# Slot tables of their own for the first and the last two graphs of a 16-graph pipeline

## The edit

Three further pairs of tables are added, for graph 0 (FIRST), graph 14 (NEXT) and graph 15 (LAST). Every place that looked up a step's slot now looks it up in the table of the graph that it works on. Graphs 1 to 13 keep the old tables. No instruction, wait or buffer is added, removed or changed; SP's program, which uses no slots, is the same. The tables are cut here to the steps that are spoken of.

```diff
+FIRST_SLOT = dict(SLOT,
...
+    stats3=70, rstd3=38, shift3=70, relu3=69, turn3=80, hT3=76, qk=80, v=99, vcopy3=95, turnM0=40, splitM0=24,
...
+FIRST_STEPS = dict(STEPS,
+    max=(6, 6, 8, 13, 15, 21, 38, 39, 42, 42, 45, 46, 47, 50, 53, 55),
+    take=(2, 5, 5, 5, 8, 11, 14, 21, 32, 33, 41, 43, 51, 52, 54, 57),
...
+    probs=(51, 55, 57, 67, 70, 71, 74, 77, 78, 82, 96, 97, 99, 99, 99, 99),
...
+NEXT_SLOT = dict(SLOT,
...
+    convsplit=21, emb=21, msg=44, parts=24, turnE=40, copyE=43, nmpT=57, xconv=88, xrelu=78, grur=110,
+    gater=113, gruz=97, gatez=101, gruh=122, gateh=123, grun=121, nin=102, nact=127, new=111, back=139, x4=166)
+NEXT_STEPS = dict(STEPS,
...
+    conv2=(37, 38, 38, 39, 40, 40, 41, 42, 43, 44, 58, 59, 60, 61, 67, 72, 73),
+    dist=(41, 43),
...
+    nmp=(48, 49, 49, 54))
+LAST_SLOT = dict(SLOT,
...
+    splitM0=25, turnM1=62, splitM1=69, outcopy0=76, outcopy1=99, outT=0, norm=1, turnY=29, yT=25, proj=37,
...
+    parts=124, turnE=42, copyE=54, nmpT=75, xconv=143, xrelu=73, grur=105, gater=98, gruz=105, gruh=106,
+    gateh=112, grun=131, nin=155, nact=159, new=155, back=194, x4=161)
+LAST_STEPS = dict(STEPS,
...
+    conv2=(39, 39, 39, 40, 40, 43, 43, 44, 46, 47, 49, 50, 55, 57, 59, 59, 62),
+    dist=(44, 49),
...
+    nmp=(60, 71, 78, 83))
+
+def slot_of(graph, step):
+
+    table = FIRST_SLOT if graph.c == 0 else LAST_SLOT if graph.c == B - 1 else NEXT_SLOT if graph.c == B - 2 else SLOT
+    return table[step]
+
+def due(slot, step, graph):
+
+    table = FIRST_STEPS if graph.c == 0 else LAST_STEPS if graph.c == B - 1 else NEXT_STEPS if graph.c == B - 2 else STEPS
+    return [k for k, at in enumerate(table[step]) if at == slot]
...
-                        for k in due(slot, "take"):
+                        for k in due(slot, "take", att):
...
-                        if at == SLOT["x3"]:
+                        if at == slot_of(tail, "x3"):
```

More of the change, by code:

```diff
@@ L72 @@
 )
-def due(slot, step):
-    return [k for k, at in enumerate(STEPS[step]) if at == slot]
+FIRST_SLOT = dict(SLOT,
+    tsplit=45, tlow=41, nmplow=96, xlow=111, stats0=99, rstd0=43, shift0=99, relu0=97, turn0=32, hT0=12, seq=32,
+    seqcopy=43, gcn=48, neg=53, x1=48, degpow=29, degrs=69, stats1=50, rstd1=0, shift1=55, relu1=60, stats2=68,
+    rstd2=0, scale2=24, turn2=71, xnT=63, uv=72, vcopy=64, uscale=66, softin=70, soft=66, x2=70, x2b=74,
+    stats3=70, rstd3=38, shift3=70, relu3=69, turn3=80, hT3=76, qk=80, v=99, vcopy3=95, turnM0=40, splitM0=24,
+    turnM1=71, splitM1=67, outcopy0=85, outcopy1=99, outT=1, yT=23, proj=11, x3=1, stats4=2, rstd4=3, shift4=6,
+    turn4=30, conv1=37, conv1relu=49, emb=14, msg=59, parts=20, copyE=52, nmpT=65, xconv=93, gater=104,
+    gatez=111, gateh=114, grun=104, nact=122, back=123)
@@ new lines @@
+FIRST_STEPS = dict(STEPS,
+    max=(6, 6, 8, 13, 15, 21, 38, 39, 42, 42, 45, 46, 47, 50, 53, 55),
+    take=(2, 5, 5, 5, 8, 11, 14, 21, 32, 33, 41, 43, 51, 52, 54, 57),
+    scores=(45, 46, 51, 52, 56, 71, 72, 72, 74, 76, 83, 88, 91, 94, 97, 99),
+    exp=(55, 58, 61, 65, 66, 66, 70, 70, 74, 77, 79, 81, 82, 86, 88, 88),
+    probs=(51, 55, 57, 67, 70, 71, 74, 77, 78, 82, 96, 97, 99, 99, 99, 99),
+    use=(57, 70, 70, 72, 76, 84, 85, 89, 94, 96, 99, 99, 99, 99, 99, 99),
+    qpart=(78, 81, 88),
+    kpart=(79, 86, 99),
+    qrest=(93, 94),
+    krest=(93, 97),
+    agg=(32, 32, 33, 33),
+    lap=(79, 79, 80, 80),
+    colsum=(2, 7, 17, 22),
+    conv2=(38, 39, 39, 40, 40, 40, 40, 41, 42, 43, 47, 60, 61, 66, 71, 72, 86),
+    near=(52, 54),
+    mask=(36, 46, 51, 55),
+    nmp=(57, 58, 58, 59))
@@ new lines @@
+NEXT_STEPS = dict(STEPS,
+    max=(0, 2, 4, 7, 15, 28, 32, 40, 42, 43, 45, 46, 47, 49, 53, 57),
+    take=(0, 0, 1, 2, 4, 5, 12, 14, 33, 40, 43, 44, 46, 48, 51, 52),
+    scores=(46, 50, 51, 52, 55, 61, 71, 72, 73, 79, 81, 87, 88, 92, 96, 97),
+    exp=(56, 58, 61, 65, 65, 70, 70, 71, 73, 75, 78, 80, 82, 85, 87, 94),
+    probs=(49, 50, 56, 56, 77, 80, 80, 82, 87, 87, 87, 93, 99, 99, 99, 99),
+    use=(68, 68, 69, 71, 79, 80, 81, 82, 92, 93, 94, 94, 96, 96, 99, 99),
+    qpart=(74, 77, 81),
+    qrest=(78, 86),
+    krest=(78, 91),
+    agg=(20, 24, 24, 25),
+    colsum=(31, 37, 38, 38),
+    conv2=(37, 38, 38, 39, 40, 40, 41, 42, 43, 44, 58, 59, 60, 61, 67, 72, 73),
+    dist=(41, 43),
+    near=(43, 44),
+    mask=(150, 153, 172, 173),
+    nmp=(48, 49, 49, 54))
@@ new lines @@
+LAST_STEPS = dict(STEPS,
+    max=(0, 1, 4, 13, 25, 27, 35, 37, 41, 43, 44, 45, 46, 47, 54, 58),
+    take=(0, 0, 1, 2, 8, 19, 21, 24, 29, 36, 36, 36, 37, 51, 66, 68),
+    scores=(45, 46, 47, 52, 56, 60, 69, 72, 73, 75, 77, 84, 87, 87, 95, 97),
+    exp=(53, 54, 55, 56, 61, 61, 64, 64, 68, 68, 72, 76, 78, 78, 95, 99),
+    probs=(40, 61, 62, 67, 72, 75, 77, 80, 80, 81, 94, 98, 98, 99, 99, 99),
+    use=(63, 67, 69, 69, 76, 81, 83, 86, 89, 90, 91, 94, 95, 95, 99, 99),
+    qpart=(73, 74, 79),
+    kpart=(73, 77, 85),
+    qrest=(74, 82),
+    krest=(80, 86),
+    agg=(23, 23, 25, 29),
+    colsum=(34, 39, 40, 40),
+    conv2=(39, 39, 39, 40, 40, 43, 43, 44, 46, 47, 49, 50, 55, 57, 59, 59, 62),
+    dist=(44, 49),
+    near=(54, 56),
+    mask=(157, 159, 167, 169),
+    nmp=(60, 71, 78, 83))
@@ L535, in iteration @@
                         set_late_constants()
-                    if head and slot == SLOT["rstd0"]:
+                    if head and slot == slot_of(head, "rstd0"):
                         inverse_root(f_var, f_mom, f_rstd, s_fmom, s_fvar, s_frstd, head.count(4, 1),
@@ L563, in iteration @@
                     for tail, at in placed(newest_tail, late, slot):
-                        if at == SLOT["rstd4"]:
+                        if at == slot_of(tail, "rstd4"):
                             inverse_root(t_var, t_mom, t_rstd, s_tmom, s_tvar, s_trstd, tail.count(1, 1),
                                          s_th, tail.count(1))
-                        if at == SLOT["tlow"]:
+                        if at == slot_of(tail, "tlow"):
                             pool.wait_ge(s_tsp, tail.count(1, 1))
@@ L570, in iteration @@
                                                ).then_inc(s_tl, 1)
-                        if at == SLOT["nmplow"]:
+                        if at == slot_of(tail, "nmplow"):
                             pool.wait_ge(s_nmp, tail.count(1, 1))
@@ L574, in iteration @@
                                                ).then_inc(s_nl, 1)
-                        if at == SLOT["xlow"]:
+                        if at == slot_of(tail, "xlow"):
                             pool.wait_ge(s_xc, tail.count(1, 1))
@@ L578, in iteration @@
                                                conv_h[:, PAD:PAD + N].bitcast(F32), ALU.subtract).then_inc(s_xl, 1)
-                        for t in due(at, "mask"):
+                        for t in due(at, "mask", tail):
                             pool.wait_ge(s_mask, tail.count(16, 16))
@@ L777, in iteration @@
                                               conv_h[:, PAD:PAD + N].bitcast(F32), ALU.subtract).then_inc(s_cl, 1)
-                        if at == SLOT["emb"]:
+                        if at == slot_of(tail, "emb"):
                             dve.wait_ge(s_embp, tail.count(1, 1))
@@ L783, in iteration @@
                                               ALU.add).then_inc(s_emb, 1)
-                        if at == SLOT["parts"]:
+                        if at == slot_of(tail, "parts"):
                             dve.wait_ge(s_emb, tail.count(1, 1))
@@ L820, in iteration @@
                             dve.tensor_copy(sq[:, :], nsq[:, :]).then_inc(s_sc, 1)
-                        if at == SLOT["xconv"]:
+                        if at == slot_of(tail, "xconv"):
                             dve.wait_ge(s_c2, tail.count(1, 1))
@@ L825, in iteration @@
                                                      in1=t_hT[:, :], op0=ALU.mult, op1=ALU.add).then_inc(s_cs, 1)
-                        if at == SLOT["nin"]:
+                        if at == slot_of(tail, "nin"):
                             dve.wait_ge(s_hn, tail.count(1, 1))
@@ L834, in iteration @@
                             dve.tensor_tensor(h_n[:, :], p_conv[:, :], h_n[:, :], ALU.add).then_inc(s_ni, 1)
-                        if at == SLOT["new"]:
+                        if at == slot_of(tail, "new"):
                             dve.wait_ge(s_n, tail.count(1, 1))
@@ L844, in iteration @@
                                                      op0=ALU.mult, op1=ALU.add).then_inc(s_new, 1)
-                        if at == SLOT["x4"]:
+                        if at == slot_of(tail, "x4"):
                             dve.wait_ge(s_nb, tail.count(1, 1))
@@ L877, in iteration @@
                     if att:
-                        for k in due(slot, "exp"):
+                        for k in due(slot, "exp", att):
                             exps(att, k)
                         for group in range(2):
-                            if slot == SLOT[f"outcopy{group}"]:
```

(63 more changed lines are left out.)

106 lines of the change are left out of this document (57 added, 49 removed).

## The computation

```python
h = jnp.maximum(_layernorm(x), 0.0)
x = x + _L0_gnn_ref(h, adj, ...)   # adj @ (h @ W) + bias, PReLU
h = jnp.maximum(_layernorm(x), 0.0)
x = x + _L1_gnn_ref(h, adj, ...)   # norm, normalised Laplacian, two products, softplus
h = jnp.maximum(_layernorm(x), 0.0)
x = x + _L2_gnn_ref(h, adj, ...)   # 8-head attention, scores + log(adj + 1e-6), output projection
h = jnp.maximum(_layernorm(x), 0.0)
x = x + _L3_gnn_ref(h, adj, ...)   # conv1, conv2 of 17 taps; exp(-dist) * adj message passing; GRU gates
```

## Baseline

| | |
|---|---|
| time, median of 3 runs (lowest to highest) | 1310.21 us (1306.84 to 1310.4) |
| profiled execution: time, span | 1308.36 us, 1306.6 us |
| PE, DVE, ACT, POOL busy, share of the span | 87%, 79%, 64%, 29% |
| busy in 200 to 273 us (73 us): PE, DVE, ACT | 68.75, 64.16, 52.38 us |
| busy in 1190 to 1220 us (30 us): PE, DVE, ACT | 26.33, 22.60, 13.51 us |
| busy in 1220 to 1250 us (30 us): PE, DVE, ACT | 27.42, 19.57, 17.76 us |
| busy in 1250 to 1280 us (30 us): PE, DVE, ACT; granted clock | 21.26, 8.42, 8.99 us; 0.72 |
| busy in 1280 to 1307 us (27 us): PE, DVE, ACT; granted clock | 14.67, 4.90, 5.21 us; 0.87 |
| same late step (DVE h_n, line 830) of two successive graphs on the chain | 1108 and 1182 us |

### One profiled run, no edit

How to read it: one execution, slowest core, us unless ns; L and a number is a source line. 1 busy time by engine, 2 the same in 40 slices (tenths; PEclk the granted TensorE clock), 3 DMA queues, 4 the chain that set the end, 5 groups by cost and what they waited for, 6 DMA issues and landing times.

```text
span 1306.6 us, 18680 instructions
## 1 busy us (share of the span) xinstructions
PE 1137.8 (87%) x5952; PEld 677.4 (52%) x5984; DVE 1030.3 (79%) x2443; ACT 830.2 (64%) x1601; POOL 375.3 (29%) x390
## 2 busy tenths in 40 slices
PE   2356899898999999898999999898999999898975
PEld 2233364646555564655556564646555565645353
DVE  1247788998988898988989898998989898987831
ACT  2225668585865768576776768585867767583622
POOL 4202142422414142421514142422414142411102
PEclk9677999999999999989999999999999999998978
DMA  4030402213030402203040402213030403021000
GB/s 125 1 113 1 137 10 73 83 46 101 25 130 10 141 14 75 80 26 121 10 145 10 132 23 74 81 48 99 28 127 10 145 9 122 25 65 49 33 9 9
DMA packets 86578, 83.82 MB, mean 64 GB/s; under 512 B 12240, under 2 KB 70096, under 8 KB 86480
## 3 DMA queue, kind: packets, MB, share of 16 engines
q1 hardware_dynamic: 86480, 82.63, 20.0%
HBM read 65.42 MB, written 16.78 MB: 63 GB/s over the span
## 4 chain that ended last, share of the span: by engine, by line
PE 50%; DVE 33%; ACT 6%; issue 4%; POOL 2%; SPq 2%; DMA 1%; DVEq 0%; POOLq 0%; ACTq 0%; another core or an unknown queue 0%
DVE maxes L635 12%; PE p_out L1060 8%; PE p_exp L1047 8%; PE p_max L1039 4%; PE p_f L1136 4%; PE p_out L1223 4%; PE p_conv L1233 3%; PE p_out L1233 3%; DVE f_stat L618 2%; ACT f_h L861 2%; PE p_conv L1198 2%; PE p_f L1128 2%; PE p_conv L1199 2%; PE p_conv L1200 2%; PE p_f L1031 2%
## 5 line engine op out<-in xcount | busy, mean ns | idle before, releaser
L635 DVE TENSOR_REDUCE maxes<-p_max 128x1 f32<-128x512 f32 x512 | 325.9, 680 | 103.7 <-PE p_max L1039 103.3
L659 DVE SCALAR_TENSOR_TENSOR pr<-adj_T,pr 128x1024 f32<-128x1024 f32 x256 | 321.3, 1280 | 31.6 <-ACT pr L869 30.5
L869 ACT ACTIVATE pr<-p_exp 128x512 f32<-128x512 f32 x512 | 279.0, 602 | 58.0 <-PE p_exp L1047 56.6
L1039 PE MATMUL p_max<-k_st,q_st 96*128 96x512 bf16 x512 | 172.0, 396 | 43.4 <-DVE maxes L635 32.3
L1047 PE MATMUL p_exp<-q_st,k_st 99*128 99x512 bf16 x512 | 162.0, 388 | 4.4 <-ACT pr L869 3.4
L1060 PE MATMUL p_out<-pr,vals 128*32 128x512 f32 x1024 | 135.8, 608 | 1.5 <-DVE pr L659 1.5
L1198 PE MATMUL p_conv<-conv_h,w_conv2h 128*128 128x512 f32 x272 | 130.0, 478 | 3.4 <-DVE conv_l L776 3.4
L1199 PE MATMUL p_conv<-conv_h,w_conv2l 128*128 128x512 f32 x272 | 108.2, 398 | 0.0
L1039 PEld LDWEIGHTS p_max<-k_st,q_st 96*128 96x128 bf16 x512 | 46.6, 100 | 118.7 <-DVE maxes L635 80.8
L1200 PE MATMUL p_conv<-conv_l,w_conv2h 128*128 128x512 f32 x272 | 108.0, 397 | 0.0
L1047 PEld LDWEIGHTS p_exp<-q_st,k_st 99*128 99x128 bf16 x512 | 44.7, 99 | 111.6 <-ACT pr L869 75.0
(11 more groups left out here) (210 smaller groups left out, 2135.2 us busy)
## 6 DMA issues: line engine op xcount, KB each, us to landing
adj_T<-adj_t SPq DMA_DIRECT2D x16, 1024.0 KB, 5.8
mask_T<-adj_t SPq DMA_DIRECT2D x16, 1024.0 KB, 8.2
q_st<-q_dram SPq DMA_DIRECT2D x192, 64.0 KB, 2.5
k_st<-k_dram SPq DMA_DIRECT2D x192, 64.0 KB, 2.5
q_dram<-q_part SPq DMA_DIRECT2D x48, 128.0 KB, 1.7
k_dram<-k_part SPq DMA_DIRECT2D x48, 128.0 KB, 1.7
x_in<-x SPq DMA_DIRECT2D x16, 256.0 KB, 2.9
out<-x SPq DMA_DIRECT2D x16, 256.0 KB, 2.4
```

Of the source, the lines that this page charges most:

```text
L635: dve.tensor_reduce(maxes[:, h, 2 * half + b:2 * half + b + 1], p_max[:, b, :], AX.X, ALU.max).then_inc(s_mx, 1)
L659: dve.scalar_tensor_tensor(out=pr[:, r, :, :], in0=adj_T[:, att.par, t, :].unsqueeze(1).to_broadcast([P, 2, N]), scalar=ADJ_EPS, in1=pr[:, ...
L869: act.activation(pr[:, k % RING, b, :], p_exp[:, b, :], ACT.Exp).then_inc(s_e, 1)
L1039: pe.matmul(p_max[:, b, :], q_st[0:SCORE_ROWS, att.par, h, qb * P:qb * P + P], k_st[0:SCORE_ROWS, att.par, h, :], start=True, stop=True).t ...
```

## On the chip

The edit saved 0.55% of the run time.

Over 20 runs each, the kernel with the three tables took 1297.85 us in the median (1289.62 to 1306.85), the one before 1304.79 us (1295.54 to 1317.43). The ratio is 0.9945 with a 95% interval of 0.9924 to 0.9966: some 7 us, or 0.55%, faster.

The account below looks back on a forecast made before the run. Steady iterations of some 73 us were taken as bound by PE and DVE together. Drain 5 us, iteration 17 2 us and fill 2 us sum to 9 us of 1310: 1301 us, between 1291 and 1309.

Parts of the forecast that it names:

- the tail of the last graphs: Draining of the pipeline, a chain of short dependent steps where better order was to give about 5 us.
- iteration 17: Attention of graph 15 beside the tail of graph 14; PE busy 26 to 27 of 30 us, room for perhaps 2 us.
- the fill: Start of the pipeline: a maximum and a probability product on DVE now follow graph 1's chain, about 2 us.
- the steady graphs: Graphs 1 to 13 keep their order in iterations of some 73 us; no gain counted.
- x3 ahead of the steps of graph 14: Last graph on DVE: x3 no longer waits behind two updates of graph 14 it does not need, 1.4 us.
- Taps of conv2 ahead of the message products: Layer 3 of the last graph on PE: sixteen taps precede the first message product, distances start three taps earlier, 3 us.
- Reset gate first: Last graph's gates: the update gate's products, issued second, overlap the reset gate's activation, 0.7 us.
- The way to the other side: Iterations 15 and 16: four pushed maxima and products of 1.2 us each on nearly full DVE, ending at 1315 us; slower 0.07.

## Looking back

### Why the prediction was right

The forecast was 9 us less, from four terms: 5 us in the tail of the last graphs, 2 us in iteration 17, 2 us in the fill, nothing from the steady graphs. Measured were 6.9 us (1304.79 to 1297.85 us, ratio 0.9945). The main cause is the drain: with the tables of graphs 14 and 15 alone the kernel took 0.9955 (0.9934 to 0.9976) of the time before, with the table of graph 0 alone 1.0002 (0.9983 to 1.0022). In the profiles, the stretch from x3 of graph 14 to the end shrank from 121.08 to 113.13 us, and to 113.04 us with the last two tables alone.

**x3 ahead of the steps of graph 14, forecast 1.4 us: right.** Before, the projection ended at 1251.02 us and x3 (line 767) started at 1252.52 us, since DVE still had two updates of graph 14 (lines 840 and 843) before it:

```profile
1251.18 0.69 DVE L840 SCALAR_TENSOR_TENSOR h_n<-t_z,h_n 128x512 f32<-128x512 f32 x1
1251.90 0.69 DVE L843 SCALAR_TENSOR_TENSOR h_n<-h_n,t_r 128x512 f32<-128x512 f32 x1
1252.52 0.68 DVE L767 TENSOR_TENSOR x<-p_exp,x2b 128x512 f32<-128x512 f32 x1
```

After, the projection ended at 1245.34 us and x3 started at 1245.37 us, and these updates follow it:

```profile
1245.37 0.69 DVE L853 TENSOR_TENSOR x<-p_exp,x2b 128x512 f32<-128x512 f32 x1 [0.29 <-PE p_exp L1265]
```

From the copy of the last attention output to x3 it took 8.38 us instead of 9.99 us.

**Taps of conv2 ahead of the message products, forecast 3 us: right.** From x3 to the first gate product it took 33.91 us instead of 36.89 us. Before, the gates (line 1233) waited for the last step behind conv2 (conv_l), 3.6 us after PE had ended conv2 (line 1200):

```profile
1285.38 0.40 PE L1200 MATMUL p_conv<-conv_l,w_conv2h 128*128 128x512 f32 x1
1289.41 0.52 PE L1233 MATMUL p_conv<-t_high,w_gruh 128*128 128x512 f32 x1 [3.64 <-POOL conv_l L577]
```

With the old order put back for these steps alone, it took 35.30 us, against 31.92 us in a kernel with the new order and the same granted clock. One detail was read wrongly: the distances were to start three taps earlier, but only the transposes ahead of them do (5 taps instead of 8 precede them); the first distance follows 8 taps instead of 9. The work on PE is the same in both orders; what counts is that conv2 has the longer way to the gates behind it, so it has to end first.

**Reset gate first, forecast 0.7 us: right.** From the first gate product to the end it took 16.42 us instead of 17.19 us, and 16.39 us with the tables of the last two graphs alone. In two more kernels with the reset gate first it took 16.92 and 16.90 us, because their last four transposes ran at 1.2 GHz (1.12 and 1.11 us instead of 0.66 us). The gain is read from the profiles; this step was not tried alone.

**Iteration 17, forecast 2 us: right in size, but the size was a guess.** The forecast said only that PE's idle time there left room. From x3 of graph 14 to that of graph 15 it took 67.00 us before and 62.77 to 62.82 us in all four profiles of kernels with the new tables for both graphs. Of these 4.2 us, 1.6 us are those of x3 above, and 2.6 us lie before. PE's idle time from x3 of graph 14 to the last attention output fell from 7.44 us (57.01 less 49.57 busy) to 5.35 us (54.42 less 49.07). Which moved step freed which idle time was not tried one by one, so the cause of this part stays open.

**The fill, forecast 2 us: not settled.** The forecast was that a maximum and a probability product on DVE would no longer stand ahead of graph 1's chain. Only the maximum moved, and this gained nothing: layer 0 of graph 1 started 68.26 us after that of graph 0 before and 68.83 us after, since PE's products for it, which wait for graph 1's adjacency, ended only at 93.17 us before and 93.71 us after, so the maximum had been hidden behind them. A probability product still stood ahead of graph 1's softplus, but there the profile did gain: from layer 0 of graph 1 to this softplus step (the one on DVE) it took 31.25 us instead of 32.85 us. With the table of graph 0 alone, the fill up to layer 0 of graph 3 was 1.3 us shorter, and the time (ratio 0.9983 to 1.0022) is too coarse to show 2 us or to rule them out. In the kernel after, a stall of a small DVE product (deg_rs, told of below) in iteration 3 took the gain back: 216.25 us against 215.52 us before. Without that stall, a third kernel with this table took 212.73 us.

**The way to the other side, disturbed iterations 15 and 16: it came, but small, and not by the forecast mechanism.** The forecast feared pushed maxima and products on DVE; its own figures, four of 1.2 us in each of two iterations, make 9.6 us and not the loss that 1315 us would need. With the last two tables alone, the stretch from layer 0 of graph 13 to x3 of graph 14 took 214.19 us instead of 212.90 us: 1.3 us given back. The 5.2 us that the kernel after lost there contain 4 us of a late load and the half clock behind it, which the kernel with the last two tables alone, in the same order at this point, did not have. The new table of graph 14 also put its deg_rs beside other GpSimd instructions: it took 1.23 us in these two profiles and 4.74 and 4.77 us in two more kernels with this table, 0.60 us in the old order. The iteration from layer 0 of graph 14 to that of graph 15 took 73.7 us in the first two and 79.6 us in the others, 72.4 us in the old order. How often this stall falls is not known. From the profile with the last two tables alone, 8.0 us won in the drain, less 1.3 us given back and with nothing from the fill, make 6.7 us. That this lies so near to the measured 6.9 us is in part luck, since such stalls and the clock move single executions by more.

**The starting point.** The forecast time of 1301 us was reckoned from the median of three runs, 1310.21 us; over 20 runs the kernel before has 1304.79 us, and over 18 later ones, those beside the kernels with some of the tables, 1300.79 us. That is why the measured 1297.85 us lies below the forecast although the gain was smaller than forecast.

### What to carry to other kernels

In a software pipeline that one order serves, look at the filling and the draining stretches by themselves: there the chain of dependent steps sets the time, and it pays to issue first, on each engine, the step with the longest way still to go (conv2 before the message products: 3 us; x3 before the previous graph's updates: 1.6 us). Tables of their own for the last two graphs gave 0.45% here, the one for the first graph nothing that could be measured (0.17% faster to 0.22% slower). To size a change of half a per cent, cut the profiles at common instructions and compare stretch by stretch, because the steady iterations alone differed by 11 us between single executions of the same order (722.04 to 733.35 us).

### What the runs showed of the hardware

**A small DVE product sometimes waits for a whole run of GpSimd instructions.** deg_rs, a product of 8 columns, took 0.59 us in most iterations and 4.28 us in some. Even the 0.59 us is mostly a wait: with no GpSimd instruction beside it, deg_rs took 0.13 to 0.17 us, and with one, in all 80 cases of the six profiles, it ended 0.02 to 0.03 us after the end of a GpSimd instruction. In the kernel before, for graph 5, POOL's and DVE's timelines were:

```profile
400.40 1.29 POOL L569 TENSOR_TENSOR t_low<-t_hT,t_high 128x512 fp32r<-128x512 f32 x1
401.63 4.96 POOL L582 TENSOR_TENSOR near<-near,mask_T 128x512 f32<-128x512 f32 x4
```

```profile
402.33 4.28 DVE L715 TENSOR_TENSOR deg_rs<-deg_pow,deg_nz 128x8 f32<-128x8 f32 x1
406.54 0.68 DVE L635 TENSOR_REDUCE maxes<-p_max 128x1 f32<-128x512 f32 x1
```

It ends at 406.61 us, with POOL's four products (406.59 us). Two kernels with the same order at this point, in iteration 3, show that the order does not decide it. First all three tables, then the table of graph 0 alone, POOL and DVE each:

```profile
182.69 1.27 POOL L655 TENSOR_TENSOR t_low<-t_hT,t_high 128x512 fp32r<-128x512 f32 x1
183.91 3.73 POOL L668 TENSOR_TENSOR near<-near,mask_T 128x512 f32<-128x512 f32 x3
```

```profile
183.39 4.28 DVE L801 TENSOR_TENSOR deg_rs<-deg_pow,deg_nz 128x8 f32<-128x8 f32 x1
```

```profile
184.67 1.27 POOL L655 TENSOR_TENSOR t_low<-t_hT,t_high 128x512 fp32r<-128x512 f32 x1
185.90 1.27 POOL L668 TENSOR_TENSOR near<-near,mask_T 128x512 f32<-128x512 f32 x1
```

```profile
185.38 0.59 DVE L801 TENSOR_TENSOR deg_rs<-deg_pow,deg_nz 128x8 f32<-128x8 f32 x1
```

In both, deg_rs starts 0.70 us after POOL's t_low. In the second it ends as t_low ends (185.97 and 185.94 us); in the first it misses that moment and ends with the three products that follow (187.67 and 187.64 us). In the six profiles deg_rs started 0.69 to 0.72 us after the start of a GpSimd instruction 69 times; 60 of them took about 0.6 us and nine 4.26 to 4.29 us, so from outside it looks like chance. Counting the two of graph 14 (4.74 and 4.77 us), the six profiles hold 0, 0, 1, 2, 2 and 6 such stalls, and the one with six has the longest span, 1312.4 us. Each holds up the maxima and probability products behind it by some 3.7 us, and the iterations with one were 2.8 to 5.9 us longer than the same iteration without it, so this is a large part of the spread between these profiles; that it makes the spread of the unprofiled runs was not shown.

The Trainium skill, in SBUF — State Buffer, section "Who interferes with whom", says that a DVE instruction with two inputs in SBUF contends with a GpSimd instruction that reads SBUF, and that the port pair they share is an exclusive lock. The trace agrees that deg_rs, a product of two inputs in SBUF, ends only when a GpSimd instruction has ended (0.02 to 0.03 us after it). It differs in length: the page speaks of the pair being held for one whole instruction, while here DVE was passed over for three or four in a row (4.28 us, with 1.24 us for each product), and the measurement decides.

**The clock after a short idle time.** In the kernel after, PE stood idle for 2.84 us ahead of a product of line 1203 that then took 2.09 us for 8 instructions. The window of the 3.4 us from there has a mean granted clock of 0.52, so nearly all of it ran at 1.2 GHz:

```profile
1033.60:1037.00 3.40, 3.36 (x14) 2.94 (x15) 1.53 (x8) 1.82 (x6) 1.26 (x2) 0.52 0.02 8
```

With the tables of the last two graphs alone, PE was idle for 1.24 us at this place, the clock stayed at 2.4 GHz and the same product took 1.16 us:

```profile
1031.95 1.16 PE L1203 MATMUL p_f<-seq,adj_T 128*128 128x129 f32 x8 [1.24 <-ACT seq L984]
```

From this product to layer 0's update of the same graph it took 6.30 us against 4.76 us, so the fall of the clock cost 1.5 us. The other 2.4 us between layer 0 of two successive graphs (75.51 against 71.54 us) come from the product's later start, 69.21 us instead of 66.78 us after the previous graph's update.
